# A fused four-layer kernel: first layer's loop written out, its first token maximum in two halves, and its first two norms in another order

## The edit

The schedule of the first layer is written out for all eight chunks, so that no engine loops. Chunk 0's maximum over its 8 tiles is taken as two halves (tiles 0 to 3 behind tile 3, tiles 4 to 7 at the start of chunk 1) and a combining step. The last two steps of the weights' rounding, which stood ahead of that maximum, go to tiles 2 and 3 of chunk 1, and the buffer of the rounding goes from `h` to `q`'s place. In the setup block, ScalarE reads and roots chunk 0's mean ahead of all four weight splits, and VectorE's first two splits go behind its norm scaling. Chunk 1's mean, read and root leave the setup block for the time just behind tile 0 of chunk 0; its scaling, high piece and low piece come two tiles later (VectorE 2 to 4, ScalarE 3 to 5, VectorE 4 to 6).

```diff
                         base_terms(dve, 1)
-                        split_weights(None, dve, raw_a[:], up_hi, up_lo, by_tile[0:2], uph_ready, upl_ready)
                         dve.wait_ge(small_in, 80)
...
                         norm0.dve_newton(dve, 0)
                         norm0.dve_scale(dve, 0, True)
+                        split_weights(None, dve, raw_a[:], up_hi, up_lo, by_tile[0:2], uph_ready, upl_ready)
...
                         norm0.act_square(act, 0, True)
-                        act.wait_ge(up_in[0], 32)
-                        split_weights(act, None, raw_a[:], up_hi, up_lo, by_tile[0:2], uph_ready, upl_ready)
                         norm0.act_read(act, 0, True)
                         norm0.act_root(act, 0)
-                        split_weights(act, None, raw_a[:], up_hi, up_lo, by_tile[2:4], uph_ready, upl_ready)
+                        act.wait_ge(up_in[0], 32)
+                        split_weights(act, None, raw_a[:], up_hi, up_lo, by_tile[0:4], uph_ready, upl_ready)
                         act.wait_ge(x_in[1], 16)
                         norm0.act_square(act, 1)
                         norm0.act_hi(act, 0, 0)
-                        norm0.act_read(act, 1)
-                        norm0.act_root(act, 1)
...
-                        norm0.pe_mean(pe, 1)
...
-                wround = h[:, 1, 0:4].rearrange("p m t -> p (m t)")
+                wround = place("wround", [P, 2048], F32, Q_AT)[:]
...
-                    with fori(1, 3, 1) as i:
-                        for par in range(2):
-                            engine_iter(i * 2 + par, par, "cpynrg")
-                    engine_iter(6, 0, "cpynrg")
-                    engine_iter(7, 1, "cpynrg")
+                    for c in range(2, CHUNKS):
+                        engine_iter(c, c % 2, "cpynrg")
...
                                     gelu(c, m)
+                                if m == 0 and early(c, 1):
+                                    norm0.act_read(act, 1)
+                                    norm0.act_root(act, 1)
...
-                                if m == 3 and "n" in what:
+                                if m == (5 if early(c, 1) else 3) and "n" in what:
                                     n, k = norm_of(c + 1)
                                     n.act_hi(act, k, 1 - par)
...
-                            if "p" in what:
+                            if "p" in what and "y" not in what and early(c, 2):
+                                maximum_rest(0, 0)
+                            elif "p" in what:
                                 token_max(c - 1, 1 - par)
...
-                                if early(c, 1) and m == 7:
-                                    quantize_weights(2)
-                                    quantize_weights(3)
+                                if early(c, 1) and m == 3:
+                                    maximum_part(0, 0)
...
+                                if "p" in what and "y" not in what and early(c, 2) and m in (2, 3):
+                                    quantize_weights(m)
-                                if m == 2 and "n" in what:
+                                if m == (4 if early(c, 1) else 2) and "n" in what:
                                     n, k = norm_of(c + 1)
                                     n.dve_scale(dve, k)
...
-                                if m == 4 and "n" in what:
+                                if m == (6 if early(c, 1) else 4) and "n" in what:
                                     n, k = norm_of(c + 1)
                                     n.dve_lo(dve, k, 1 - par)
...
                                     hidden(c, par, m)
+                                if m == 0 and early(c, 1):
+                                    norm0.pe_mean(pe, 1)
```

More of the change, by code:

```diff
@@ L165, in _ @@
                                                 base=-3, pattern=[[0, B]], channel_multiplier=1).then_inc(set_pool, 1)
-                        norm0.pool_sum(pool, 0, True)
                         nc.gpsimd.memset(pieces[:], 0.0).then_inc(rows_set, 1)
@@ L171, in _ @@
                         for n, first in enumerate(32 * g + part for g in range(4) for part in range(2)):
+                            if n == 3:
+                                norm0.pool_sum(pool, 0, True)
                             pool.wait_ge(rows_set, 3 + n)
@@ L567, in layer0_attention, with schedule @@
                 gen_act = sem("gen_act")
-                def schedule(engine_iter, fori):
+                def schedule(engine_iter):
                     engine_iter(0, 0, "cnr")
                     engine_iter(1, 1, "cpnrg")
-                    with fori(1, 3, 1) as i:
-                        for par in range(2):
-                            engine_iter(i * 2 + par, par, "cpynrg")
-                    engine_iter(6, 0, "cpynrg")
-                    engine_iter(7, 1, "cpynrg")
+                    for c in range(2, CHUNKS):
+                        engine_iter(c, c % 2, "cpynrg")
                 def early(c, n):
@@ L909, in close @@
                             pass
-                        schedule(it0, pool.Fori)
+                        schedule(it0)
                         n, k = norm_of(CHUNKS + 1)
@@ L987, in it0 @@
                                     n.act_root(act, k)
-                        schedule(it0, act.Fori)
+                        schedule(it0)
                         def q_part(u):
@@ L1368, in diagonal, with maximum_part, maximum_rest @@
                                                         ALU.mult, ALU.mult).then_inc(diag_ready, 1)
[L1370 to L1374, removed]
-                                                    apply_absolute_value=True).then_inc(part_ready, 1)
[L1377 to L1381, removed]
+                        def maximum_part(c, par):
+                            dve.wait_ge(h_ready, c * 8 + 4)
+                            if c > 0:
+                                dve.wait_ge(r_psum, c * 2)
+                            nc.vector.tensor_reduce(mx_part[:], h[:, par, 0:4].rearrange("p m t -> p t m"), AX.X, ALU.max,
+                                                    apply_absolute_value=True).then_inc(part_ready, 1)
+                        def maximum_rest(c, par):
+                            dve.wait_ge(h_ready, c * 8 + 8)
+                            if c > 0:
+                                dve.wait_ge(mxT_ready, c)
+                            nc.vector.tensor_reduce(mx[:], h[:, par, 4:8].rearrange("p m t -> p t m"), AX.X, ALU.max,
                                                     apply_absolute_value=True).then_inc(part_ready, 1)
-                            dve.wait_ge(part_ready, 2)
+                            dve.wait_ge(part_ready, 4 if c > 0 else 2)
                             nc.vector.tensor_tensor(mx[:], mx[:], mx_part[:], ALU.max).then_inc(mx_ready, 1)
@@ L1412, in it0 @@
                                     quantize_weights(m - 6)
-                                if "p" in what and "y" not in what and early(c, 2) and m == 0:
-                                    dve.wait_ge(wq, 6)
                                 if "c" in what:
@@ L1418, in it0 @@
                                     if m == 4 and isinstance(c, int) and c == CHUNKS - 1:
-                                        maximum_part()
+                                        maximum_part(CHUNKS - 1, 1)
                                     gated(c, par, m)
@@ L1446, in it0 @@
                                     quantize(c - 1, 1 - par, 3)
-                                if m == 4 and "n" in what:
+                                if m == (6 if early(c, 1) else 4) and "n" in what:
                                     n, k = norm_of(c + 1)
                                     n.dve_lo(dve, k, 1 - par)
-                        schedule(it0, dve.Fori)
+                        schedule(it0)
                         def q_part(u):
@@ L1733, in _ @@
                         last, (n, k) = CHUNKS - 1, norm_of(CHUNKS + 1)
-                        maximum_rest()
+                        maximum_rest(CHUNKS - 1, 1)
                         token_scales(last, bank[0][:])
@@ L1847, in it0 @@
                                     down(c, k)
-                        schedule(it0, pe.Fori)
+                        schedule(it0)
                         def normed(v):
```

## The computation

```python
def layer0(x, cond, norm_w, up_w, down_w):
    scale = cond @ norm_w.T + 1.0
    ms = mean(x * x, axis=-1)
    h = x * (scale[:, None, :] * rsqrt(ms + 1e-6))
    val, gate = split(h @ up_w.T, 2)             # 1024 each
    h = val * gelu(gate)
    hq = act_quant(h)       # 127 / max|h| of a token, rounded
    wq = weight_quant(down_w)   # to -1, 0, 1 by mean|w|
    return hq @ wq.T + x
x = layer0(x, cond, ...)
x = x + alpha_a * attention(ada_rmsnorm(x))      # 16 heads
x = x + alpha_f * swiglu(ada_rmsnorm(x))
x = x + up_b(relu(down_b(x)))    # weights generated from cond, one pair per sequence
x = layernorm_with_condition(x)
```

## The kernel as it stood

| what | value |
|---|---|
| median of 3 runs | 909.55 us (907.78 to 910.88) |
| profiled execution | 911.78 us, its span 910.3 us, granted TensorE clock 0.983 |
| busy share of the span: PE, DVE, ACT, POOL | 91%, 77%, 55%, 48% |
| first layer's first up-projection matmul | starts at 26.04 us |
| PE busy, 20 to 80 us, in steps of 20 us | 17.65, 17.58, 16.24 us |
| PE busy, 80 to 320 us | 235.75 of 240 us |

### Profiler output for the unedited kernel

How to read it: one execution, slowest core, us unless ns; L and a number is a source line. 1 busy time by engine, 2 the same in 40 slices (tenths; PEclk the granted TensorE clock), 3 DMA queues, 4 the chain that set the end, 5 groups by cost and what they waited for, 6 DMA issues and landing times. The chain is left out here.

```text
span 910.3 us, 22207 instructions
## 1 busy us (share of the span) xinstructions
PE 831.5 (91%) x9131; PEld 628.3 (69%) x9131; DVE 700.4 (77%) x865; ACT 504.0 (55%) x713; POOL 440.7 (48%) x301
## 2 busy tenths in 40 slices
PE   4789999999999977766899999999999998999996
PEld 3566666676676634655787887878878886777774
DVE  6486886967879896698788888888888866566566
ACT  4453454444535515665776686766876467365451
POOL 4362221323322543477677767777678646541100
PEclk9999999999999979999999999999999999999999
DMA  9324233342334315310000000000000000686771
GB/s 297 112 74 141 93 118 118 93 140 93 118 121 134 109 58 170 115 23 14 2 14 13 14 2 14 14 14 13 2 14 15 13 13 3 152 177 160 183 187 70
DMA packets 59788, 73.47 MB, mean 81 GB/s; under 512 B 20720, under 2 KB 45296, under 8 KB 59120
## 3 DMA queue, kind: packets, MB, share of 16 engines
q1 hardware_dynamic: 59696, 72.15, 28.6%
HBM read 46.57 MB, written 21.36 MB: 75 GB/s over the span
## 5 line engine op out<-in xcount | busy, mean ns | idle before, releaser
L425 PE MATMUL bank<-norm_hi,ff_hi 128*128 128x512 f32 x256 | 108.6, 424 | 5.2 <-ACT f_g L1056 3.2
L927 ACT ACTIVATE g<-bank 128x512 f32<-128x512 f32 x64 | 38.3, 598 | 130.1 <-PE bank L427 130.0
L427 PE MATMUL bank<-norm_hi,ff_lo 128*128 128x512 f32 x256 | 100.1, 391 | 0.0
L426 PE MATMUL bank<-norm_lo,ff_hi 128*128 128x512 f32 x256 | 100.1, 391 | 0.0
L812 POOL TENSOR_TENSOR pT_lo<-pr,pT_hi 128x1024 bf16<-128x1024 f32 x32 | 79.7, 2495 | 27.1 <-ACT pT_hi L1039 27.1
L1284 DVE TENSOR_TENSOR h<-bank,g 128x512 f32<-128x512 f32 x64 | 44.1, 689 | 62.2 <-PE bank L427 62.1
L427 PE MATMUL bank<-norm_hi,k_lo 128*128 128x512 f32 (+1 forms) x256 | 87.0, 340 | 0.0
L1533 DVE TENSOR_TENSOR f_lo<-f_h,f_hi 128x512 fp32r<-128x512 f32 x64 | 73.4, 1147 | 13.7 <-ACT f_hi L1063 13.7
L425 PE MATMUL bank<-norm_hi,k_hi 128*128 128x512 f32 x128 | 62.6, 489 | 4.8 <-DVE up_lo L437 2.4
L1528 DVE TENSOR_TENSOR f_h<-bank,f_g 128x512 f32<-128x512 f32 x64 | 43.8, 684 | 29.7 <-PE bank L427 25.0
L1784 PE MATMUL score<-raw_a,hsd 128*128 128x512 f32 x112 | 60.4, 621 | 5.2 <-ACT raw_b L938 5.2
(11 more groups left out here) (254 smaller groups left out, 2559.3 us busy)
## 6 DMA issues: line engine op xcount, KB each, us to landing
raw_a<-in_genW SPq DMA_DIRECT2D x64, 256.0 KB
generated<-raw_b SPq DMA_DIRECT2D x32, 512.0 KB, 3.0
wd<-generated SPq DMA_DIRECT2D x16, 512.0 KB, 5.7
wu<-generated SPq DMA_DIRECT2D x16, 512.0 KB, 6.8
x<-in_xT SPq DMA_DIRECT2D x8, 512.0 KB, 13.1
vB<-vT SPq DMA_DIRECT2D x64, 64.0 KB
out_T<-o SPq DMA_DIRECT2D x16, 256.0 KB, 6.7
raw_a<-in_upT SPq DMA_DIRECT2D x4, 512.0 KB, 8.3
```

Of the source, the lines that this page charges most:

```text
L425: nc.tensor.matmul(out_, w_hi, hi, start=start, stop=False)
L426: nc.tensor.matmul(out_, w_hi, lo, start=False, stop=False)
L427: return nc.tensor.matmul(out_, w_lo, hi, start=False, stop=stop)
L927: nc.scalar.activation(g[:, m % 2], bank[2 * (m % 2)][:], ACT.Gelu).then_inc(g_ready, 1)
```

## Expected

The prediction took TensorE to bound the first layer almost everywhere. About 6 us gained by the maximum less about 3 us lost by the norms, nothing from the loop, made 3 us gained: likeliest 906.4 us, range 903.4 to 910.2.

## On the chip

The kernel needs nearly the same time, 0.44% more.

The changed kernel takes 912.95 us (median of 7 runs, 910.85 to 916.96) against 909.08 us before (7 runs, 907.78 to 910.88): ratio 1.0044, 95% interval 1.0027 to 1.0061, about 4 us slower.

What follows compares the result with a forecast made beforehand.

Steps and rivals of the forecast that it cites:

- The bound: First layer: TensorE bounds it almost everywhere, so only what keeps TensorE idle or slow there counts.
- nothing for the loop: First layer's loop: writing it out should give nothing, as TensorE shows no wait there that looping makes.
- 6 us gained by the maximum: Chunk 0's token maximum, halved: 3.76 us of TensorE waiting plus 2.5 us of low clock, about 6 us gained.
- 3 us lost by the norms: Chunk 0, from chunk 1's moved norm: later tile 4 and a held-up third chunk's mean, about 3 us lost.
- the root with its table loads: Chunk 0: chunk 1's root with its own table load (1.28 us) comes between two gelus, so a second load follows.
- the late weight pieces: Chunk 0: its weight splits wait behind chunk 1's root and the table loads; no separate size given.
- tile 4 of chunk 0 1.5 us later: Chunk 0: tile 4 starts 1.5 us later, though behind shorter gaps; part of the 3 us lost.
- a hold-up of the third chunk's mean by 1 to 1.5 us: Third chunk's mean: held up 1 to 1.5 us by the second chunk's later norm; part of the 3 us lost.
- strongest way to the other side: Chunk 0: second table load and late splits open two gaps of 2 us or more, lowering the clock; 5 us, 911.5 us.
- The clock's 2.5 us: Behind the maximum's wait: granted clock 0.78, 14 matmuls in four microseconds where the next four hold 18; about 2.5 us more.

## Looking back

### Why the change made the kernel slower where a gain was forecast

**The bound was right.** The forecast took TensorE to bound the first layer, and the differences read from the traces there are waits of TensorE or its lower clock behind one.

**The sum.** The forecast was nothing for the loop, 6 us gained by the maximum and 3 us lost by the norms. Measured step by step, writing out the loop brings the kernel to 0.9970 of before (2.7 us gained), the halved maximum to 0.9938 (2.9 us gained) and the norms to 1.0044 (9.6 us lost): 4 us lost in all.

**The main cause: the second chunk's norm within the first chunk.** The forecast took the moved mean, the root with its table loads and the late weight pieces to make tile 4 of chunk 0 1.5 us later, "behind shorter gaps", and the norm to lose 3 us in all. This term was mis-sized, by almost a factor of three, and on the wrong path: with only the second chunk's norm put back the kernel takes 904.86 us, 0.9952 of before, against 912.95 us and 1.0044 with the whole change; the norm's move costs 0.92%, 8.4 us. Tile 4 started 5.0 us later (47.55 us against 42.53), not 1.5. The greater part is one order of two steps on ScalarE: with its read and root placed behind tile 0's weight split instead of ahead of it, and nothing else altered, the kernel takes 907.77 us, 0.67% (6.1 us) less. VectorE takes its steps in order; it stood 4.02 us before this weight piece, then ran three steps that nothing was waiting for yet, and came to tile 1's product 3.3 us after the gelu had ended. TensorE waited 4.32 us ahead of tile 3 and the granted clock was 0.50 in the window from 40 to 44 us. The early root did harm twice: it also started GpSimd's Newton steps just when VectorE got its piece, and beside them the three VectorE steps took 5.27 us, against 2.58 us in the kernel before. The order turned round removes both, so what each costs by itself is not shown. The forecast followed the last weight piece, which gates tile 4, and not the product of tile 1, which stands behind the first piece in VectorE's queue and gates tile 3. The other part of this term, a hold-up of the third chunk's mean by 1 to 1.5 us, came about as a wait of 1.64 us; with the scaling late and the mean, read and root back in setup, such a wait (1.59 us) made no difference outside the intervals.

The forecast's strongest way to the other side, gaps of 2 us or more in chunk 0 that lower the clock, with 911.5 us, is in kind what happened, with 912.95 us; it stood at a chance of 0.13 for slower. That its figure is so near is partly luck: the loop's gain of 2.7 us is not in it, and the maximum's gain is 3.1 us too large in it, which nearly cancel.

**The table loads are real and the smaller part.** Each took 1.28 us; with the root behind the weight piece both are still there, tile 3 waits only 0.64 us and the clock stays at 1.00 from 32 to 48 us. Of the 4.32 us in the changed kernel, about 1 us is by estimate the gelu's own lateness behind the loads and the root (4.32 less the 3.3 us that its product stood in VectorE's queue). The Trainium skill, page "ScalarE: Activation LUTs", section "What ACT_TABLE_LOAD costs", puts a load at about 1283 ns and a drain of about 1380 ns beside it; here the load agrees, and no drain is seen (the read ends at 31.55 us, the load starts at 31.56 and the root at 32.85).

**The maximum: right in kind, too large.** The forecast gave the halved maximum 6 us, 3.76 us of waiting and 2.5 us of clock. With the loop written out and the norms as before, the halves bring the kernel from 0.9970 to 0.9938 of before, 2.9 us, with intervals that overlap a little (0.9956 to 0.9985 and 0.9914 to 0.9962). The clock's 2.5 us did not follow from the windows given for it: 14 matmuls where the next four microseconds hold 18 are about 0.9 us. The wait for the maximum went, but a new one of 1.90 us, for the pieces of the token scales that TensorE turns, stands 2 tiles on, and the clock is 0.70 in the window that holds it. The token scales now come while GpSimd makes the next norm's Newton steps, and VectorE's small steps, 0.17 to 0.23 us each in the kernel before, where GpSimd had finished, mostly take over 1 us each. In the changed kernel, where this wait is 2.93 us, the timelines of VectorE and GpSimd show it:

```profile
69.70 1.29 POOL L288 TENSOR_TENSOR norm_nt<-norm_mse,norm_y 128x512 f32<-128x512 f32 x1
...
69.77 1.25 DVE L1336 TENSOR_SCALAR tok<-tok 128x4 f32<-128x4 f32 x1
...
71.07 2.64 POOL L291 TENSOR_TENSOR norm_nt<-norm_nt,norm_y 128x512 f32<-128x512 f32 x2
...
71.26 1.12 DVE L1346 TENSOR_SCALAR pieces<-tok 128x4 fp32r<-128x4 f32 x1
...
72.42 0.17 DVE L1348 SCALAR_TENSOR_TENSOR pieces<-tok,pieces 128x4 fp32r<-128x4 f32 x1
72.50 1.24 DVE L1346 TENSOR_SCALAR pieces<-tok,wscale 128x4 fp32r<-128x4 f32 x1
73.77 1.30 DVE L1348 SCALAR_TENSOR_TENSOR pieces<-tok,wscale,pieces 128x4 fp32r<-128x4 f32 x1
73.79 1.26 POOL L295 TENSOR_TENSOR norm_rinv<-norm_y,norm_nt 128x512 f32<-128x512 f32 x1
```

A step of 4 elements lasts until about the end of the GpSimd step beside it: the first ends at 71.02 us, as GpSimd's first (70.99) does. The Trainium skill, page "SBUF — State Buffer", section "SBUF: two separate sides", says that VectorE and GpSimd share one pair of ports as a lock, which a GpSimd instruction, or a VectorE instruction of the kinds that need the pair (a two-port mode, or two inputs in SBUF), holds to its end. These rows agree for most steps (the step at 72.42 was not held).

**The loop was wrong.** The forecast said that writing out the loop gives nothing, because TensorE shows no wait there that looping makes. The trace had four such waits, 1.2 us each, for ScalarE's copy behind a table load that stood behind the first gate's wait. With the loop alone written out the kernel takes 907.18 us, 0.9970 of before, 2.7 us less. Without it the change is slower still: with the loop back it takes 916.88 us, 1.0084.

**What stays open.** In the traces the move of the second chunk's norm costs 4.9 us up to the turn of chunk 1's maximum (106.98 against 102.05 us), in the times 8.4 us. Over the whole first layer the gap is wider: chunk 7's last gelu comes 2.2 us earlier in the changed kernel's trace than in the trace before (310.81 against 313.04 us), while the times are 4 us longer. So the sizes of the costs rest on the times of the runs, the mechanism on the traces, and the difference of several us between them is in no trace here. Single executions scatter by as much: from chunk 7's last gelu to the last 16 upward matmuls, nearly all of it work that no edit here touches, the ten traces take 583.7 to 588.9 us. One part that differs between executions is the clock behind the wait for these turned pieces (last section), but that it makes up the rest is not shown.

### What to carry to other kernels

When a step is put into an engine's queue, follow all that stands behind it in this queue and in the queues that wait for it, in order, and not only the tile that needs the step's own result: here the cost came through a weight piece that a third engine met before the work that mattered. Moving the step behind that piece, with nothing else altered, took the kernel from 1.0044 to 0.9977 of before. Look also at which engine the moved step releases, and what that runs beside. In a loop, look where the table load stands to the first wait of the next pass, and when a reduction is made shorter, look at what its successors will run beside.

### What the runs showed of the hardware that was not expected

A wait of almost the same length, for the turned pieces of the token scales, lowered TensorE's granted clock in one execution and not in another. The changed kernel waited 2.93 us ahead of 75.13 us, and the window behind it (us, busy, matmuls, granted clock, DMA) is

```profile
76.00:80.00 4.00, 4.00 (x17) 1.00 0.00 0
```

while the one with the setup order back waited 2.98 us ahead of 74.85 us:

```profile
76.00:80.00 4.00, 4.00 (x13) 0.57 0.00 0
```

Behind the second, the gelu of the tile after next came 8.71 us after the end of the wait, against 7.14 us behind the first, 1.6 us later. The other runs are as mixed: a wait of 3.13 us left the clock at 1.00 in the changed kernel with the loop back, and waits of the same 3.13 us were followed by 0.63 in the two kernels with chunk 1's root moved (behind the weight piece, and back to setup); a wait of 1.90 us, in the kernel with both norms back, was followed by 0.70. These are single executions of different kernels, and what decides is not shown. So a single trace does not tell the price of a wait of this length.
